# x1 and its parts laid out by contraction half, and the residual added in place

### Which function is being tuned?

```python
# x: (8, 256, 256), cond_8: (8, 8)
out  = einsum('btc,oc->bto', x, W_base) + b_base
h    = einsum('btc,erc->bter', x, As)                       # R = 16
x1   = x + out + 2.0 * einsum('bter,eor,be->bto', h, Bs, cond_8)
# top 2 of softmax(cond_8), normalised: dense_w (8, 8)
def mlp(x, g, u, d):                                        # 256 -> 1024 -> 256
    return (gelu_tanh(x @ g) * (x @ u)) @ d
y    = sum_e dense_w[:, e] * mlp(x1, skill_gate[e], skill_up[e], skill_down[e])
result = x1 + y + mlp(x1, shared_gate, shared_up, shared_down)
```

### What was edited?

x1, x1_hi and x1_lo held, for each pair, item 0 with its two halves and then item 1 with its two halves. They now hold half 0 of both items and then half 1 of both items. So what a shared matmul reads (one half, both items) is one run of 512 columns, and what the splitting into parts reads and writes (one item, both halves) is two blocks of 256. The residual is added into x1, and the store reads x1; the buffer y is gone. The residual no longer waits for the stores of the pair before, and the making of x1 waits for the stores of two pairs before.

```diff
--- before.py
+++ after.py
@@ -107,7 +107,6 @@
         gelu = sb("gelu", [P, 2, PT])
         hid = sb("hid", [P, 2, PT])
         hid_hi, hid_lo = sb("hid_hi", [P, HB, PT], F32R), sb("hid_lo", [P, HB, PT], F32R)
-        y = sb("y", [P, KH, PT])
 
         def bank(name):
             return ctx.enter_context(nc.psum_tensor(name, [P, PT], F32))
@@ -157,19 +156,19 @@
 
         def x1_item(tile, it, i):
 
-            return tile[:, cols(parity(it) * (ITEMS * IC) + i * IC, IC)]
+            v = tile[:].rearrange("p (n t) -> p n t", t=T)
+            start = parity(it) * (KH * ITEMS) + i
+            if isinstance(start, int):
+                return v[:, start:start + (KH - 1) * ITEMS + 1:ITEMS, :]
+            return v[:, bass.DynSlice(start, KH, ITEMS), :]
 
         def x1_chunk(tile, it, i, k):
 
-            return tile[:, cols(parity(it) * (ITEMS * IC) + i * IC + k * T, T)]
+            return tile[:, cols(parity(it) * (KH * PT) + k * PT + i * T, T)]
 
         def x1_pair(tile, it, k):
 
-            v = tile[:].rearrange("p (n t) -> p n t", t=T)
-            start = parity(it) * (ITEMS * KH) + k
-            if isinstance(start, int):
-                return v[:, start:start + (ITEMS - 1) * KH + 1:KH, :]
-            return v[:, bass.DynSlice(start, ITEMS, KH), :]
+            return tile[:, cols(parity(it) * (KH * PT) + k * PT, PT)]
 
         def cols(start, n):
             return slice(start, start + n) if isinstance(start, int) else bass.ds(start, n)
@@ -196,7 +195,7 @@
             def store_y(it):
                 for m in range(KH):
                     sp.wait_ge(y_done, it * KH + (m + 1))
-                    sp.dma_start(outT_v[:, m, cols(it * PT, PT)], y[:, m, :]).then_inc(y_stored[m], 16)
+                    sp.dma_start(outT_v[:, m, cols(it * PT, PT)], x1_pair(x1, it, m)).then_inc(y_stored[m], 16)
 
             def load_pair(it, first=False, last=False):
                 for r in range(ROUTED):
@@ -416,6 +415,9 @@
             def x1_make(it, i):
 
                 dve.wait_ge(l0_ready, it * ITEMS + (i + 1))
+                if not isinstance(it, int) or it >= 2:
+                    for m in range(KH):
+                        dve.wait_ge(y_stored[m], 16 * (it - 1))
                 for m in range(KH):
                     ins = nc.vector.scalar_tensor_tensor(
                         x1_chunk(x1, it, i, m), l0_ps[i][:, m * T:(m + 1) * T], bias[:, m:m + 1],
@@ -440,11 +442,8 @@
                     dve.wait_ge(out_ready, it * (KH - 1) + (m + 1))
                 else:
                     dve.wait_ge(down_done, it * STEPS + STEPS)
-                if earlier(it):
-                    dve.wait_ge(y_stored[m], 16 * it)
-                nc.vector.tensor_tensor(y[:, m, :].rearrange("p (i t) -> p i t", t=T),
-                                        out_ps[m][:].rearrange("p (i t) -> p i t", t=T), x1_pair(x1, it, m),
-                                        ALU.add).then_inc(y_done, 1)
+                nc.vector.tensor_tensor(x1_pair(x1, it, m), out_ps[m][:], x1_pair(x1, it, m), ALU.add) \
+                  .then_inc(y_done, 1)
 
             def pair(it, first=False, last=False):
                 for s, (is_shared, n) in enumerate(KINDS):
```

### What does the profiler show before the change?

One profiled execution on the slowest core, in us unless ns is written; L12 is line 12 of the kernel. 1 busy time (PEld: TensorE's weight loads), 2 busy tenths in 40 slices (PEclk: granted clock), 3 DMA queues, 4 the chain that ended last, 5 costly groups with the idle time before them and its releaser, 6 DMA issues.

```text
span 433.0 us, 8037 instructions
## 1 busy us (share of the span) xinstructions
PE 422.3 (98%) x3054; PEld 395.0 (91%) x3054; DVE 282.7 (65%) x369; ACT 230.1 (53%) x302; POOL 4.9 (1%) x9
## 2 busy tenths in 40 slices
PE   6899999999999999999999999999999999999995
PEld 4899999999999999999999999999999999999995
DVE  6898684876667476576567847477656656665552
ACT  5686574555556445464545645346554544555431
POOL 3100000000000000000000000000000000000000
PEclk9999999999999999999999999999999999999999
DMA  4774442283444344124545323424334444332001
GB/s 156 309 254 164 180 182 88 97 324 117 156 137 152 127 145 147 66 81 148 195 145 173 103 99 110 145 81 145 136 100 149 167 146 147 95 124 74 2 0 50
DMA packets 14077, 58.62 MB, mean 135 GB/s; under 512 B 1377, under 2 KB 3681, under 8 KB 14049
## 3 DMA queue, kind: packets, MB, share of 16 engines
q1 hardware_dynamic: 14048, 58.24, 38.7%
HBM read 56.14 MB, written 2.10 MB: 134 GB/s over the span
## 4 chain that ended last, share of the span: by engine, by line
PE 96%; DVE 1%; DMA 1%; ACT 0%; issue 0%; SPq 0%
PE out_ps L528 10%; PE out_ps L527 10%; PE gate_ps L526 10%; PE out_ps L526 10%; PE gate_ps L527 10%; PE gate_ps L528 10%; PE up_ps L527 10%; PE up_ps L526 10%; PE up_ps L528 10%; PE l_ps L526 1%; PE l_ps L527 1%; PE l_ps L528 1%; DMA x_in<-x 1%; DVE x L420 0%; DVE prob L366 0%
## 5 line engine op out<-in xcount | busy, mean ns | idle before, releaser
L387 DVE TENSOR_TENSOR w_lo<-w_raw,w_hi 128x1536 fp32r<-128x1536 f32 x64 | 112.2, 1753 | 4.8 <-ACT w_hi L289 4.7
L296 ACT ACTIVATE gelu<-gate_ps 128x512 f32<-128x512 f32 x96 | 57.2, 596 | 102.0 <-PE gate_ps L528 102.0
L289 ACT ACTIVATE w_hi<-w_raw 128x1536 fp32r<-128x1536 f32 x64 | 94.7, 1480 | 0.1
L459 DVE SCALAR_TENSOR_TENSOR hid<-gelu,route_w,up_ps 128x512 f32<-128x512 f32 x64 | 47.8, 746 | 71.3 <-PE up_ps L528 45.3
L308 ACT ACTIVATE hid_hi<-hid 128x512 fp32r<-128x512 f32 x96 | 60.6, 631 | 61.4 <-DVE hid L456 43.2
L387 DVE TENSOR_TENSOR hid_lo<-hid,hid_hi 128x512 fp32r<-128x512 f32 x96 | 66.0, 687 | 19.0 <-ACT hid_hi L308 19.0
L528 PE MATMUL out_ps<-hid_hi,w_hi 128*128 128x256 f32 x256 | 72.2, 282 | 0.0
L527 PE MATMUL out_ps<-hid_lo,w_hi 128*128 128x256 f32 x256 | 72.0, 281 | 0.0
L526 PE MATMUL out_ps<-hid_hi,w_lo 128*128 128x256 f32 x256 | 72.0, 281 | 0.0
L526 PE MATMUL gate_ps<-x_hi,w_lo 128*128 128x256 f32 (+1 forms) x256 | 71.4, 279 | 0.1
L527 PE MATMUL gate_ps<-x_lo,w_hi 128*128 128x256 f32 (+1 forms) x256 | 71.1, 278 | 0.0
(11 more groups left out here) (78 smaller groups left out, 616.4 us busy)
## 6 DMA issues: line engine op xcount, KB each, us to landing
w_raw<-experts SPq DMA_DIRECT2D x64, 768.0 KB, 4.4
s_raw<-shared SPq DMA_DIRECT2D x8, 384.0 KB, 3.2
x_in<-x SPq DMA_DIRECT2D x4, 512.0 KB, 4.8
outT<-y SPq DMA_DIRECT2D x8, 256.0 KB, 2.9
small_in<-small SPq DMA_DIRECT2D x1, 293.0 KB, 2.8
base<-base_wT SPq DMA_DIRECT2D x1, 256.0 KB, 4.3
```

Of the source, the lines that this page charges most:

```text
L289: nc.scalar.activation(w_hi[:, r % SPLIT, :], w_raw[:, r % RAW, :], ACT.Copy).then_inc(w_hi_done, 1)
L296: nc.scalar.activation(gelu[:, s % 2, :], gate_ps[s % 2][:], ACT.Gelu_apprx_tanh) \
L387: return nc.vector.tensor_tensor(out, value, hi.bitcast(F32), ALU.subtract)
L459: ins = nc.vector.scalar_tensor_tensor(hid[:, s % 2, :], gelu[:, s % 2, :], w, up_ps[s % 2][:], ALU.mult, ALU.mult)
```

### How fast was the old version?

| what | value |
|---|---|
| time, median of 3 runs | 435.54 us (435.39 to 442.0) |
| span of the profiled execution | 433.0 us |
| TensorE matmuls busy | 422.3 us (98%) |
| TensorE weight loads busy (they overlap) | 395.0 us (91%) |
| VectorE busy | 282.7 us (65%) |
| ScalarE busy | 230.1 us (53%) |
| granted TensorE clock | 9 in every slice (90% or more of full speed) |
| stores of the output | 8, 256 KB each |

### Faster or slower?

The edit cost 0.65% of the run time.

The kernel after takes 439.63 us (median of 20 runs, 435.59 to 442.22), the kernel before 435.46 us (median of 20), 4.17 us less. The ratio of after to before is 1.0065, with a 95% interval of 1.0045 to 1.0084: slower by 0.65%, some 2.8 us. This ratio is smaller than that of the medians because it compares means, 438.51 and 435.67 us, and leaves out the two runs of after and the one of before that lie over 1.5% above the fastest of their kernel.

What follows compares the result with a forecast made beforehand. TensorE was taken to set the time, the chain that ended last being 96% in its matmuls. 435.5 us less 1.1 to 2.2 us from shorter matmuls gave 434.0 us, range 431.5 to 436.0.

Steps and rivals of the forecast that it cites:

- the premise: TensorE sets the time, its matmuls being 96% of the last chain; only matmul length, waits reaching TensorE or the tail matter.
- The matmuls: Shared-step gate and up matmuls reading x1 as one run: 3 to 6 ns less on each of 372, 1.1 to 2.2 us.
- VectorE, ScalarE and the tail: Residual add stays at 0.688 us, only the last of eight on the path; strided x1 parts cost nothing.
- The new wait: Making x1 waits for stores of two pairs before, landing 2.9 us after issue, some 10 steps earlier: no wait.
- late stores: Stores so late that VectorE's new wait stalls TensorE in two pairs, 2 x 2.9 us, giving 441.3 us.

### Why was the prediction wrong?

The forecast was 434.0 us, 1.5 us below before, from shorter matmuls; the time is 439.63 us, slower by a ratio of 1.0065 (1.0045 to 1.0084).

**The main cause.** The change gives TensorE other code (four register instructions fewer in the loop over pairs 1 and 2), and with it the head of the loop is often no longer at hand when the loop goes back to it. By an estimate that is so in most executions: 11 of the 20 runs take over 439 us, more than any execution that was traced without the stall (at most 438.5). It is fetched again, and TensorE stands still: in the trace of after 2.78 us between the last matmul of pair 1 and the first of pair 2, with no semaphore waited for, a branch that takes 4.82 us instead of 0.23, and 27 packets of code instead of 19. That the place of this code is the cause was shown by moving the loop: put at the start of a 16 KiB block of code, the kernel takes 435.36 us with the layout before and 435.35 with the layout after; put 216 instructions into a block, it takes 439.34 and 439.52. With the place held, nothing is left of the difference that these runs can tell from zero. Of the 4 us, 2.3 to 2.8 are the idle time in the traces; most of the rest goes with a lower clock, which in one trace fell to 1.2 GHz behind the stall and cost 1.7 us.

How it comes about, as far as the runs show it: code comes in pieces of 16,384 bytes. This agrees with the Trainium skill, page "Runtime: NRT & Kernel Launch", section "Instruction fetch mechanics", by which each engine's instruction memory is refilled in 16 KiB blocks of 256 instructions and TensorE's holds 128 KiB, that is eight blocks. The loop has 1,620 instructions before and 1,616 after (counted in the traces, each matmul twice, for its weight load): 6.3 blocks. At the start of a block it lies in seven; the second turn then fetched nothing. At 216, 216 + 1,620 = 1,836 is over 7 x 256 = 1,792, so it lies in eight; shortly behind the entry into the last a further block was fetched (at 217.33 us, ahead of the branch at 219.51), and at the branch the head had to be fetched too (at 221.54). The same section also says that a taken branch stalls if its target is outside a window of two pages; for TensorE these runs show otherwise, since a jump back over more than six blocks took 0.25 us, and the measurement decides. Where the loop lies in the two kernels as they stand was not read off directly. From how far behind the edge of a block the fetches begin in the kernels whose loop was moved, it is estimated that the last block is entered less than 20 instructions, about 1 us, ahead of the branch, in both kernels. That would be close enough for the next fetch to drive out the head in some executions and not in others; the traces do not show this step, only that the same TensorE code stalled in one execution and not in another (the kernel after, and the one with its layout alone).

**The step that failed** is the premise: that the change could matter only through the length of a matmul, a wait that reaches TensorE, or the tail. TensorE's own instruction stream was left out, put at nothing without a reason, though the change rewrites the addresses that it computes; in its place the runs showed 4 us for where the loop lies in the code.

**The matmuls.** A second step failed too. The gain of 3 to 6 ns on each of 372 gate and up matmuls of the shared steps, 1.1 to 2.2 us, did not come. Twelve of them take 2.80 us after, as before: 0.233 us each, with one run of 512 columns or with two of 256. The step between 0.230 us (operand hid) and 0.233 us (operand x1) belongs to something other than the break; what that is was not tried.

**VectorE, ScalarE and the tail.** That these would not change was right: the residual add takes 690 ns where it took 688, the splitting of x1 into its parts, now by blocks, 632 and 692 ns where it took 632 and 693, and TensorE waits once for a part of x1, for 1.7 us, in the trace of before as in that of after.

**The new wait.** That the making of x1 would find the stores of two pairs before done was right: VectorE never waits for a store when it makes x1, and with the residual in place alone the kernel took 435.59 us, ratio 0.9998 (0.9975 to 1.0021). The strongest way to a slower kernel that was named, late stores, did not happen; the kernel became slower by another way.

**What stays open.** Why four instructions fewer bring the stall. With four waits put back into the loop the kernel still took 438.92 us in the median, scattered from 434.37 to 441.75, and with four ahead of it 439.36 us in four runs. So the length alone does not decide, and the difference between the two streams at the edge of the block was not found. Nor was it counted how often each kernel stalls: of the kernel after there is one trace, and it has the stall.

### What carries over to other kernels?

In a long loop (here 6.3 blocks of 16 KiB of TensorE's code) its place in the code can be part of the time, here 0.9%: look at the number of code packets and at "issue" idle time at the back edge before you credit or blame an edit for half a per cent. Compare two versions with their loops put in the same place, or a change that does nothing can look like a loss. And compare the start times of the matmuls of two traces one by one: here all of the difference up to the last matmul lay in two spots, and further traces told the spot that chance had made from the other.

### What was not expected of the hardware?

- The second turn of a loop of 1,620 instructions on TensorE ran for 104 us with no fetch of code where the loop lay in seven blocks; where it lay in eight, the back edge cost 2.3 to 2.8 us of TensorE's time.
- Behind such a stall the clock fell to 1.2 GHz in one of the three traces that show a stall, which cost another 1.7 us; near the start it fell behind 3 us of idle time for 3 to 7 us in some traces and not in others.
- A moving operand in two blocks of 256 columns costs TensorE the same 0.233 us as one run of 512.
